# Output bias as an opening product, and all low halves of the attention result and early weights on VectorE

## The diff under test

The bias is no longer added by GpSimd. ScalarE rounds 64 equal rows of it into `be_r`, VectorE overwrites rows 32 to 63 with the low half, and a product with `one_r` (1 in rows 0 and 32, else 0) opens each accumulation of the out projection. `att_low` and `low01` move from GpSimd to VectorE; `low01(i-1)` now stands behind `norm1(i)`, and the last one ahead of the last `residual_norm2`.

```diff
-            def att_low(b):                         # GpSimd
-                pool.wait_ge(a_at, KD * b + 2)
-                g.tensor_tensor(at_l[:, 1, :], av[:, 1, :], at_h[:, 1, :].bitcast(F32), ALU.subtract)\
-                    .then_inc(g_at, 1)
-            def low01(i):                           # GpSimd
-                ...
-            def residual(b):                        # GpSimd
-                pool.wait_ge(v_xn, LT * (b + 1))
-                g.tensor_tensor(xall[:, bass.ds(b * LT, LT), :], xall[:, bass.ds(b * LT, LT), :],
-                                be_b[:, :].rearrange("p (a n) -> p a n", a=1).broadcast_to([P, LT, D]),
-                                ALU.add).then_inc(g_res, 1)
             with pool.Fori(1, B) as i:
                 key_blocks(i)
-                residual(i)
-                att_low(i - 1)
                 halves_rstd2(i - 1)
                 value_blocks(i)
-                low01(i)
@@ ScalarE, ahead of high01(0)
+            act.wait_ge(d_w, 64)
+            a.activation(be_r[:, :], be_b[:, :], ACT.Identity).then_inc(a_be, 1)
@@ VectorE
+            def low01(i):
+                dve.wait_ge(d_raw01, 32 * (i + 1))
+                dve.wait_ge(a_w01, 2 * (i + 1))
+                v.tensor_tensor(up_flat[:, 1, bass.ds(i, 1), :], raw01[:, 0:1, :],
+                                up_flat[:, 0, bass.ds(i, 1), :].bitcast(F32), ALU.subtract).then_inc(v_w01, 1)
+                v.tensor_tensor(dn_flat[:, bass.ds(4 * i, 4), 1, :],
+                                raw01[:, 1, :].rearrange("p (c n) -> p c n", c=4),
+                                dn_flat[:, bass.ds(4 * i, 4), 0, :].bitcast(F32), ALU.subtract).then_inc(v_w01, 1)
             def residual_norm2(b):
-                dve.wait_ge(g_res, b + 1)
             def batch(i, with_router):
                 norm1(i)
+                low01(i - 1)
                 x_low(i, 0)
...
                 maxima(i, 2)
-                att_low(i - 1, (0,))
+                att_low(i - 1)
                 maxima(i, 3)
...
             att(B - 1)
-            att_low(B - 1, range(KD))
+            att_low(B - 1)
+            low01(B - 1)
             residual_norm2(B - 1)
@@ TensorE, project_out
-                    pe.wait_ge(v_at, b + 1)
-                    pe.wait_ge(g_at, b + 1)
+                pe.wait_ge(v_be, 1)
+                pe.wait_ge(v_one, 3)
+                pe.wait_ge(v_at, KD * b + KD)
                 for n in range(2):
                     for h in range(2):
                         o = slice((2 * n + h) * P, (2 * n + h + 1) * P)
+                        out_ = bankB[n][:, h * D:(h + 1) * D]
+                        mm(out_, one_r[:, :], be_r[:, :], start=True, stop=False)
                         for k in range(KD):
-                            last = three(bankB[n][:, h * D:(h + 1) * D], at_h[:, k, o], at_l[:, k, o],
-                                         we_h[:, k, :], we_l[:, k, :], k == 0, k == KD - 1)
+                            last = three(out_, at_h[:, k, o], at_l[:, k, o],
+                                         we_h[:, k, :], we_l[:, k, :], False, k == KD - 1)
                     last.then_inc(p_proj, 1)
```

More of the change, by code:

```diff
@@ L129, in build @@
         rb = sb("rb", [P, NE])
-        be_b = sb("be_b", [P, D])
+        be_b = sb("be_b", [64, D])
+        be_r = sb("be_r", [64, D], F32R)
+        one_r = sb("one_r", [64, P], F32R)
         bias = sb("bias", [P, 2, KD])
@@ L251, in build @@
             sem(n) for n in "v_wlo".split())
[L252 to L255, removed]
+        g_zero, g_kbd, g_vbd, g_rstd1, g_rstd2, g_rw, v_one, v_w01 = (
+            sem(n) for n in "g_zero g_kbd g_vbd g_rstd1 g_rstd2 g_rw v_one v_w01".split())
+        g_gi, g_si, a_be, v_be, g_vb = (
+            sem(n) for n in "g_gi g_si a_be v_be g_vb".split())
         p_kv, p_xT, p_q, p_s, p_nmT, p_sT, p_av, p_denT = (
@@ L290, in _ @@
             sp.dma_start(bv_b[:, :], bv.rearrange("(a n) -> a n", a=1).broadcast_to([P, D])).then_inc(d_w, 16)
-            sp.dma_start(be_b[:, :], be.rearrange("(a n) -> a n", a=1).broadcast_to([P, D])).then_inc(d_w, 16)
+            sp.dma_start(be_b[:, :], be.rearrange("(a n) -> a n", a=1).broadcast_to([64, D])).then_inc(d_w, 16)
             sp.dma_start(rb[:, :], router_b.rearrange("(a n) -> a n", a=1).broadcast_to([P, NE])).then_inc(d_w, 16)
@@ L303, in load01 @@
                 if not (isinstance(i, int) and i == 0):
-                    sp.wait_ge(g_w01, 2 * i)
+                    sp.wait_ge(v_w01, 2 * i)
                 sp.dma_start(raw01[:, 0, :], up[bass.ds(i, 1)].rearrange("a p n -> (a p) n")).then_inc(d_raw01, 16)
@@ L380, in value_blocks @@
                                 .broadcast_to([P, 8, 2, HE]), ALU.mult).then_inc(g_vbd, 1)
-            def low01(i):
[L384 to L393, removed]
-            def residual(b):
-                pool.wait_ge(v_xn, LT * (b + 1))
-                g.tensor_tensor(xall[:, bass.ds(b * LT, LT), :], xall[:, bass.ds(b * LT, LT), :],
-                                be_b[:, :].rearrange("p (a n) -> p a n", a=1).broadcast_to([P, LT, D]),
-                                ALU.add).then_inc(g_res, 1)
             pool.wait_ge(d_const, 16)
@@ L407, in _ @@
             pool.wait_ge(d_w, 64)
-            residual(0)
             value_blocks(0)
@@ L411, in _ @@
             rstd(rstd1[:, LT:NTOK], var1[:, LT:NTOK], NTOK - LT).then_inc(g_rstd1, 1)
-            low01(0)
             def settle():
@@ L694, in _ @@
             v.memset(seen_bf[:, :], 0.0).then_inc(v_seen, 1)
+            v.memset(one_r[:, :].bitcast(F32), 0.0).then_inc(v_one, 1)
+            dve.wait_ge(v_one, 1)
+            v.memset(one_r[0:1, :].bitcast(F32), 1.0).then_inc(v_one, 1)
+            v.memset(one_r[32:33, :].bitcast(F32), 1.0).then_inc(v_one, 1)
             def settle(n):
@@ L768, in att, with att_low @@
                     v.tensor_tensor(av[:, k, :], bankA[:, k, :], av[:, k, :], ALU.mult).then_inc(v_att, 1)
-            def att_low(b, parts):
-                for k in parts:
+            def att_low(b):
+                for k in range(KD):
                     dve.wait_ge(a_at, KD * b + k + 1)
@@ L774, in att_low @@
                         .then_inc(v_at, 1)
+            def low01(i):
[6 more added lines that the diff above has]
+                                dn_flat[:, bass.ds(4 * i, 4), 0, :].bitcast(F32), ALU.subtract).then_inc(v_w01, 1)
+            up_flat = up_w[:, :, :, :, :].rearrange("p h b k n -> p h (b k) n")
+            dn_flat = dn_w[:, :, :, :, :].rearrange("p b k h n -> p (b k) h n")
             def residual_norm2(b):
-                dve.wait_ge(g_res, b + 1)
                 for n in range(2):
@@ L924, in _ @@
             dve.wait_ge(d_w, 64)
+            dve.wait_ge(a_be, 1)
+            v.tensor_tensor(be_r[32:64, :], be_b[32:64, :], be_r[32:64, :].bitcast(F32), ALU.subtract)\
+                .then_inc(v_be, 1)
             def batch(i, with_router):
                 norm1(i)
+                low01(i - 1)
                 x_low(i, 0)
@@ L1073, in weights_low @@
                                                 .rearrange("p a n -> p (a n)"), ALU.subtract).then_inc(v_wlo, 1)
-            dve.wait_ge(g_w01, 8)
+            dve.wait_ge(v_w01, 8)
             v.memset(prime[:, 1:2], 0.0).then_inc(v_wlo, 8)
@@ L1226, in project_out @@
             def project_out(b):
-                if isinstance(b, int) and b == B - 1:
-                    pe.wait_ge(v_at, b + KD)
-                else:
-                    pe.wait_ge(v_at, b + 1)
-                    pe.wait_ge(g_at, b + 1)
+                pe.wait_ge(v_be, 1)
+                pe.wait_ge(v_one, 3)
+                pe.wait_ge(v_at, KD * b + KD)
                 for n in range(2):
```

## The program it belongs to

```python
def reference(x, ctx, Wq, bq, Wk, bk, Wv, bv, We, be, router_w, router_b, up, down):
    q = (layernorm(x) @ Wq + bq)            # (4, 512, 16 heads, 16)
    k, v = ctx @ Wk + bk, ctx @ Wv + bv     # (4, 64, 16, 16)
    A = softmax(q k^T / sqrt(16))
    x = x + (A v) @ We + be                 # the out projection and its bias
    n = layernorm(x)
    top_w, top_idx = top_k(softmax(n @ router_w + router_b), 2)
    for e in range(8):                      # comb is top_w where e was taken, else 0
        out = out + comb[:, e] * (gelu(n @ up[e].T) @ down[e].T)
    return x + out
```

## The kernel as it stood

| | |
|---|---|
| median of 3 runs | 482.08 us (481.83 to 486.08) |
| profiled execution, its own time | 479.4 us |
| its span | 477.4 us |
| PE busy | 398.1 us (83%) |
| DVE busy | 250.2 us (52%) |
| ACT busy | 193.9 us (41%) |
| POOL busy | 197.3 us (41%) |
| one 256-column product (page, L1392 on PE), mean | 280 ns |
| 72 to 115 us of the span (43 us) | PE 32.91, DVE 35.71, ACT 16.64, POOL 19.87 us busy |

### Its profile

One profiled execution on the slowest core, in us unless ns is written; L12 is line 12 of the kernel. 1 busy time (PEld: TensorE's weight loads), 2 busy tenths in 40 slices (PEclk: granted clock), 3 DMA queues, 4 the chain that ended last, 5 costly groups with the idle time before them and its releaser, 6 DMA issues.

```text
span 477.4 us, 9421 instructions
## 1 busy us (share of the span) xinstructions
PE 398.1 (83%) x2138; PEld 316.9 (66%) x2139; DVE 250.2 (52%) x678; ACT 193.9 (41%) x355; POOL 197.3 (41%) x281
## 2 busy tenths in 40 slices
PE   3796989785976975449999989898989999999980
PEld 2674666563655534237888878787877888888860
DVE  3395495997789736643233626463636336333230
ACT  2352345241533121204434737473745455444430
POOL 2515535433516001032454454555455456554541
PEclk9797999997989666559999999999999999999996
DMA  8702010410301101340222734564726222222220
GB/s 287 259 2 88 0 46 0 135 44 0 133 0 44 47 1 44 99 158 12 48 34 43 197 58 109 135 142 106 205 50 204 45 45 33 38 41 45 43 35 11
DMA packets 24848, 36.55 MB, mean 77 GB/s; under 512 B 3136, under 2 KB 15936, under 8 KB 24832
## 3 DMA queue, kind: packets, MB, share of 16 engines
q1 hardware_dynamic: 17824, 26.51, 16.3%
q0 software_dynamic: 7008, 9.86, 13.1%
HBM read 27.11 MB, written 9.24 MB: 76 GB/s over the span
## 4 chain that ended last, share of the span: by engine, by line
PE 58%; DVE 12%; issue 10%; DMA 7%; POOL 4%; ACT 4%; POOLq 1%; ACTq 1%; DVEq 0%; SPq 0%
PE bankC L1391 10%; PE bankC L1112 8%; PE bankC L1114 7%; PE bankC L1113 7%; DMA xr<-rows,idx_g 5%; PE bankC L1392 5%; PE bankB L1369 5%; PE bankA L1361 2%; PE bankA L1201 2%; PE bankM L1288 2%; POOL idx_g L437 2%; PE bankB L1112 1%; DVE put L890 1%; PE bankB L1202 1%; POOL rstd L343 1%
## 5 line engine op out<-in xcount | busy, mean ns | idle before, releaser
L1391 PE MATMUL bankC<-dn_w,q_h 128*128 x288 | 104.7, 403 | 1.2 <-DVE q_l L1047 1.2
L1392 PE MATMUL bankC<-dn_w,q_l 128*128 x288 | 80.6, 280 | 0.0
L454 POOL DMA_INDIRECT out<-x2T,idx_s x36 | 58.0, 1611 | 21.5 <-issue 21.5
L1391 PEld LDWEIGHTS bankC<-dn_w,q_h 128*128 128x128 f32 x288 | 54.1, 188 | 12.4 <-issue 1.4
L1112 PE MATMUL bankC<-up_w,xnT_h 128*128 (+1 forms) x144 | 60.9, 423 | 0.9 <-DVE xnT_l L1041 0.9
L1054 DVE SCALAR_TENSOR_TENSOR x2T<-bankC,gate,x2T 128x256 f32<-128x256 f32 x36 | 17.4, 483 | 81.1 <-ACT x2T L641 63.2
L1114 PE MATMUL bankC<-up_w,xnT_l 128*128 (+1 forms) x144 | 57.8, 402 | 0.0
L1113 PE MATMUL bankC<-up_w,xnT_h 128*128 (+1 forms) x144 | 57.5, 399 | 0.0
L1392 PEld LDWEIGHTS bankC<-dn_w,q_l 128*128 128x128 f32 x288 | 54.2, 188 | 0.0
L636 ACT ACTIVATE raw<-bankC 128x512 f32<-128x512 f32 x72 | 43.1, 599 | 24.6 <-PE bankC L1114 24.6
L443 POOL DMA_INDIRECT xr<-rows,idx_g x38 | 42.5, 1117 | 22.4 <-issue 21.8
(11 more groups left out here) (210 smaller groups left out, 768.9 us busy)
## 6 DMA issues: line engine op xcount, KB each, us to landing
xall<-up SPq DMA_DIRECT2D x24, 256.0 KB
xall<-down SPq DMA_DIRECT2D x24, 256.0 KB, 4.1
rows<-xr SPq DMA_DIRECT2D x4, 528.0 KB, 3.3
raw<-up SPq DMA_DIRECT2D x4, 512.0 KB, 4.6
raw<-down SPq DMA_DIRECT2D x4, 512.0 KB, 5.3
out<-xall SPq DMA_DIRECT2D x4, 512.0 KB, 2.8
xall<-x SPq DMA_DIRECT2D x1, 1536.0 KB, 8.5
cst<-const SPq DMA_DIRECT2D x1, 640.0 KB, 8.5
```

Source lines behind the costliest of these rows:

```text
L454: g.indirect_dma_start(out, bass.IndirectOffsetOnAxis(idx_s[:, 0:1], 0), y, None, bounds_check=T + P - 1, compute_op=ALU.add).then_inc(d_a ...
L1391: mm(bankC[:, 2, :], hT_h[:, o], wd, start=(m == 0), stop=False)
L1392: last = mm(bankC[:, 2, 0:D], hT_l[:, o], wd[:, 0:D], start=False, stop=(m == KF - 1))
```

## Measured

Run time went down by 2.9%.

| kernel | median us | runs | ratio to the kernel before (95% interval) | profiled span, us | mean granted clock |
|---|---|---|---|---|---|
| before | 481.95 | 4 | | 477.4 | 0.911 |
| changed | 468.76 | 4 | 0.971 (0.963 to 0.979) | 464.5 | 0.934 |

A forecast was written before the change was run, and what follows sets the result against it. In the first 206 us TensorE, ScalarE and VectorE pass each batch round, with VectorE on the chain at every hand-over and held up by GpSimd. 3.4 + 8.0 + 4.0 - 3.0 - 1.5 = 10.9 us saved, so 471 us, range 466 to 476.

The forecast's parts named there:

- moving `low01`: Attention part: taking `low01` off GpSimd frees 3.4 us at `xn` and 8.0 us at `hot` and `put`, less 3.0 us on VectorE.
- the bias products: Out projection: two products ahead of each first half, at most 2 x 0.28 us, four times, part hidden; 1.5 us added.
- the four `xn` of batch 1: VectorE, batch 1: 4.73 us on the chain falls to the 1.37 us of batch 2, saving 3.4 us.
- two pairs of `hot` and `put`: VectorE, two looped batches: each pair falls from 4.6 us to some 0.6 us undisturbed, saving 8.0 us in all.
- `low01` on VectorE: About 2.6 us per batch where VectorE idled 1.13 us; about 1.5 us on the chain in batches 2 and 3, 3.0 us added.
- `val`: VectorE subtraction that took 2.20 us, ending with GpSimd's bias addition; 2.0 us saved, twice, 4.0 us in all.
- The attention half: VectorE: the second attention half replaces a subtraction that GpSimd had stretched, so it adds nothing.
- The slow side: Long VectorE spans not GpSimd's doing, so the moved work comes on top: near 493 us; slower by over 1% given 0.02.

## Looking back

### Why the prediction came out right in sum, and which steps missed

The kernel went from 481.95 to 468.76 us, 13.2 us, within the range of 466 to 476 us and near the 471 us named. The direction and the mechanism held: VectorE's instructions were being stretched by GpSimd's long passes. Two steps were mis-sized by much, in opposite ways, and the sum hid it: moving `low01` was worth 20.4 us where 8.4 us were counted, and the bias products cost 9 to 11 us where 1.5 us were counted. That the sum came so near is luck. Below, `xn` are the normalised tokens, and `hot`, `put` and `val` small steps of the routing, all on VectorE.

- **The main cause: `low01` left GpSimd.** `low01` makes the low halves of the early weights. With this alone moved to VectorE the kernel took 460.75 us, 20.4 us less than before. That it was contention (GpSimd's passes holding up VectorE's instructions) is shown by the reverse: with the whole change in, but GpSimd made to run four subtractions per batch in that place whose results nobody reads, the kernel went back to 481.85 us, and `hot` and `put` took 1.28 to 1.41 us again instead of 0.27 and 0.34 us, one for each pass.
- **What it gives back** was set at 3.4 us for the four `xn` of batch 1 and 8.0 us for two pairs of `hot` and `put`. Both were there: `xn` ended 3.5 us earlier (the 4.73 us read for the four of them is only what stood on the chain for two; all four took 5.36 us before and 1.39 us after), and a `hot` and `put` pair went from 4.75 to 0.61 us in both batches. Less 3.0 us for `low01` on VectorE this came to 8.4 us, while the part alone gave 20.4 us. What was left out is TensorE's clock. Before, behind the stall for `xn`, its granted clock was 0.63 and 0.69 of 2.4 GHz over 10 us; after, 1.00. That made the next section 2.7 us shorter. The mean granted clock rose from 0.911 to 0.941 with this part alone. Behind the logits of batch 1 it was 0.52 before and 1.00 with this part alone, and from those logits to the next batch's 6.2 us were won where the `hot` and `put` pair accounts for 4.1 us. How the whole of the 12 us that the sum missed divides between clock and other shortened waits was not isolated.
- **The bias products were mis-sized.** "At most 2 x 0.28 us, four times" took the mean duration of a neighbour as a bound, and priced only two of the four bias products in each projection. The bias product spans 64 rows of TensorE between products that span 128, and each one made a quarter of the projection (six products for 128 tokens before the change) 0.51 us longer at the full clock (1.22 against 0.71 us) and 0.81 us at 1.2 GHz (2.09 against 1.28 us). With it spanning 128 rows, and nothing else changed, its pitch (the time from its start to the next start) was 0.12 us and the kernel took 457.86 us, 9 to 11 us less than with 64 rows (by the ratios to the kernel before, and by the medians). So the form of the product gave away about half of what `low01` had won. With 128 rows the whole change is only 2.9 us faster than `low01` moved alone (460.75 us), and the intervals of the two overlap: the rest of the change is worth little. The Trainium skill, "TensorEngine Tiling (Array Packing)", section "Tiling Modes", says that a change of tiling mode drains TensorE, and lists 64 rows as another mode than 128; the pitch of 0.12 us without such a change and the longer gaps with it agree.
- **`val`** was set at 2.0 us, twice. With the bias alone moved it did fall from 2.2 to 0.17 us, but from the logits of one batch to the end of `q_l` (the low half of the projected tokens) of the next only 1.4 and 0.9 us were won (15.4 to 14.0 us and 17.5 to 16.6 us), as the second `q_l` then waits 0.5 us for ScalarE's `q_h`. Moving the bias alone made the kernel 7.1 us slower (488.3 us).
- **`low01` on VectorE** was set at 2.6 us, of which 1.5 us count in batches 2 and 3. It took 2.4 us, but in batch 2 it pushed four small router instructions under GpSimd's `key_blocks` (its passes over the keys), where they took 3.2 us more; how much of that reached the end was not isolated. The prediction looked for contention only where it was to end, not where it would begin.
- **The attention half** was set at nothing, and that fits, though it was not moved alone: two uncontended subtractions took 1.28 us where one under GpSimd had taken 1.47 us, and the two other parts explain the whole by themselves (-20.4 + 7.1 = -13.3 us), within some 4 us.
- **The slow side**, near 493 us if the long spans were not GpSimd's doing, did not come: `xn`, `hot`, `put` and `val` all fell to their short lengths. Its sum also took four attention halves; the change moves three, as VectorE already made both halves of the last batch.

The Trainium skill, "SBUF — State Buffer", section "Who interferes with whom", says that VectorE's second pair of SBUF ports is GpSimd's too, and that a VectorE instruction with two inputs in SBUF, or in a mode that uses both pairs, and a GpSimd instruction that reads SBUF exclude each other: whichever starts second waits for the whole of the first. The traces agree: `val`, two inputs of 8 elements, started 0.2 us behind a GpSimd pass and ended with it, after 2.2 us. The page also says that a reduction never meets this, and before the change the maximum of the logits, started under a GpSimd pass, took 0.19 us.

### What to carry to other kernels

A VectorE instruction that took seven to thirteen times as long as its like, and ended with a GpSimd pass, was waiting, though the page counts it as busy; VectorE doing the pass itself in half of the time (1.22 against 2.4 us) was then cheaper than help. When work moves, look both at the collisions that go and at those that its new place brings about. Before a small product is set between full ones, try it in their form: here, filled up with rows of zeros, it started the next one after 0.12 us like any other, and with 64 rows instead of 128 the kernel was 9 to 11 us slower.

### What was not expected of the hardware

- 16 matmuls of 64 rows among others of 128 cost 0.51 us each at 2.4 GHz and 0.81 us at 1.2 GHz, about four times the pitch of their neighbours (0.12 and 0.21 us). The granted clock was lower as well (0.67 against 1.00 in the 5 us behind the logits of batch 1).
- A stall of TensorE was paid twice: 3.5 us of waiting for `xn` were followed by 10 us with a mean granted clock of 0.63 to 0.69, 2.7 us more.
- Eight passes of 1.2 us were added to VectorE and its busy time fell by 5.5 us, since a stretched instruction is counted as busy.
